# A graph attention kernel on one core: the f32 hot matrix is copied from the bf16 one by ScalarE instead of being compared a second time on VectorE

## Chip, cores and metric

The kernel runs on one core of a Trainium2 chip. The metric is the device time of that core in microseconds (us); before the change the median of three runs is 2072.1 us (2068.52 to 2072.93).

## What is computed

One layer of graph attention with a residual and a layer norm. There are 6250 nodes of 96 features, 206250 edges sorted by destination, and 8 heads of 12 features. The reference, cut to what matters:

```python
Q_h = (x @ Wq + bq).reshape(N, H, D)          # K_h and V_h in the same way
E = (edge_attr @ We + be).reshape(-1, H, D)
score = K_h[src_idx] * Q_h[dst_idx] / sqrt(D) * E
score = exp(clip(score.sum(-1, keepdims=True), -5.0, 5.0))
msg = V_h[src_idx] * score
wV = segment_sum(msg, dst_idx, num_segments=N)
Z = segment_sum(score, dst_idx, num_segments=N)
x = layernorm(x + (wV / (Z + 1e-06)).reshape(N, H * D))
```

## The kernel before

The work has three stages. A prologue projects all nodes and writes two tables to HBM, K and V of each node (`kv_table`, f32) and Q of each node as three bf16 parts (`q_table`). Then comes one long loop over 403 groups of 512 edges (4 tiles of 128 edges). A short tail handles the last rows of the output. The text of each engine is written by hand as its own program; each has a function `step(i, u)` that is called for group 12*i + u, and the engines meet only through semaphores. `exists(i, u, k)` asks whether the group k places further on is there, and `done(p, i, u, k)` is the count that a semaphore has once that group is done.

Because the edges are sorted, the destinations of one group fall into a window of 32 nodes. So the gather of Q by destination, and the sum over edges, are matmuls with a matrix of zeros and ones, 128 edges by 4 x 32 window places, called hot here. In one step for group g the engines do the following.

- GpSimd (POOL, `gather`, L435 to L442) issues four indirect DMAs, one for each tile (L439), which fetch the K and V rows of a group by source node. It has 12 slots: before group g it waits for `msg_ready` of group g-12 (L448) and for the indices of g, `idx_ready` (L436).
- SyncE loads the edge features of g+3, and the window of `q_table` with four DMAs (L380, L385).
- VectorE (DVE, from L599) first compares the window ids with the relative destinations of group g+2. It does so twice: `hot_bf` in bf16 (L607, two buffers) and `hot` in f32 (L614, four slots). Ahead of the second it waits for `sum_ps_ready` of g-2, the last reader of that slot (L613). Then it makes `msg` of g-1 (L636: V times the exponential), `prod` of g (L654: K times Q, which waits for the gather of g; L669: times E), adds the sums of g-2 into `acc` (L679), reduces to the score (L684) and clips it (L698).
- ScalarE (ACT, from L795) copies the transposed hot matrix `hot_t` of g+2 out of PSUM (L802), takes the exponential of g (L810) and copies the indices of g+12 (L770, `copy_indices`).
- TensorE (PE), in this order: E of g+1 (L901), the transpose of `hot_bf` of g+2 (L910), Q of g+1 from `hot_t` (L919, three bf16 matmuls), and the sums of g-1 from `msg` and the f32 `hot` (L931).

Once in 12 steps five steps in a row (u = 3 to 7) also finish 190 rows of output: VectorE copies `piece_acc` (L690), TensorE transposes it (L938), VectorE computes z, its reciprocal, the residual sum, the statistics and the result (L560, L563, L572, L576, L586), and ScalarE takes a square root (L790) with a table load before and after it.

Of the kernel before, what the change touches and what calls it, by code (L numbers as in the profile page):

```python
# [11 lines left out]
P = 128  # L12
TILE = 128
TILES = -(-EDGES // TILE)
GROUP_TILES = 4
# [3 lines left out]
WINDOW = 32  # L19
# [35 lines left out]
def gnn_resnorm(nc, x_tiles, x_nodes, edge_tiles, src, dst, first_dst, weights, out):  # L55
# [17 lines left out]
    ALU = mybir.AluOpType  # L73
# [9 lines left out]
    with ctx:  # L83
        def sb(name, shape, dt=fp32):
            return ctx.enter_context(nc.sbuf_tensor(name, shape, dt))

        def sem(name):
            return ctx.enter_context(nc.semaphore(name))
# [7 lines left out]
        window_ids = sb("window_ids", [P, WINDOW])  # L96
# [6 lines left out]
        rel = sb("rel", [P, TILES])  # L103
# [25 lines left out]
        hot = [sb(f"hot{s}", [P, GROUP_TILES, WINDOW]) for s in range(SLOTS)]  # L129
        hot_bf = [sb(f"hot_bf{b}", [P, GROUP_TILES, WINDOW], bf16) for b in range(2)]  # L130
# [80 lines left out]
        hot_ready = sem("hot_ready")  # L211
# [11 lines left out]
        sum_ps_ready = sem("sum_ps_ready")  # L223
# [26 lines left out]
        def exists(i, u, k=0):  # L250

            return not isinstance(i, int) or 0 <= KV_SLOTS * i + u + k < GROUPS

        def done(p, i, u, k=0):

            return p * GROUPS + i * KV_SLOTS + (u + k + 1)

        def slot(u, k=0):
            return (u + k) % SLOTS
# [5 lines left out]
        def kv_uses(i, u):  # L265

            return i + (1 if u >= X_GROUPS else 0)
# [15 lines left out]
        def piece_done(p, i, k=0):  # L283

            return p * PIECES + i + (k - 1)

        def has_piece(i):

            return not isinstance(i, int) or i >= LOOP_START

        def number_of_passes(eng):

            eng.wait_ge(passes_ready, 1)
            greatest = eng.value_load(high_i[0:1, 0:1], min_val=0, max_val=LAST_WINDOW - 1 + WINDOW)
            return eng.snap(greatest // WINDOW + 1)

        def rows_of(c, first=0, last=CHUNK):
            return slice(CHUNK * c + first, CHUNK * c + last)
# [163 lines left out]
        def _(dve):  # L462
# [133 lines left out]
            with dve.Fori(0, passes) as p:  # L596
                dve.wait_ge(windows_ready, 2 * p + 1)

                def step(i, u):  # L599
                    b = u % 2  # L600
                    piece = has_piece(i)
                    if exists(i, u, 2):

                        if exists(i, u):
                            dve.wait_ge(hot_ps_ready, done(p, i, u))
                        g = KV_SLOTS * i + (u + 2)
                        nc.vector.tensor_tensor(  # L607
                            hot_bf[b][:, :, :],
                            window_ids[:, :].unsqueeze(1).to_broadcast([P, GROUP_TILES, WINDOW]),
                            rel[:, bass.ds(GROUP_TILES * g, GROUP_TILES)].unsqueeze(2)  # L610
                            .to_broadcast([P, GROUP_TILES, WINDOW]), ALU.is_equal).then_inc(hot_bf_ready, 1)
                        if exists(i, u, -2):
                            dve.wait_ge(sum_ps_ready, done(p, i, u, -2))  # L613
                        nc.vector.tensor_tensor(  # L614
                            hot[slot(u, 2)][:, :, :],
                            window_ids[:, :].unsqueeze(1).to_broadcast([P, GROUP_TILES, WINDOW]),
                            rel[:, bass.ds(GROUP_TILES * g, GROUP_TILES)].unsqueeze(2)
                            .to_broadcast([P, GROUP_TILES, WINDOW]), ALU.is_equal).then_inc(hot_ready, 1)
                    if piece and u == PIECE_U + 1:
                        dve.wait_ge(node_ps_ready, piece_done(p, i))  # L620
                        add_z(piece_buffers, PIECE_PARTITIONS).then_inc(z_ready, 1)
# [50 lines left out]
                    if exists(i, u, -2):  # L672

                        g = KV_SLOTS * i + (u - 2)
# [59 lines left out]
        @block.scalar  # L734
        def _(act):

            def stage_a(c):
                h = c % 2
                act.wait_ge(table_ps_ready, 2 * c + 1)
                if c >= 2:  # L740
                    act.wait_ge(kv_written[h], 16 * (c // 2))
                nc.scalar.copy(kv_stage[:, h, 0:PART_A, :], banks[:, 0:PART_A, 0:2 * DIM])
                nc.scalar.copy(q_rest[:, rows_of(c, 0, PART_A), :], banks[:, 0:PART_A, 2 * DIM:3 * DIM]
                               ).then_inc(a_staged, 1)

            def high_part(c):
                act.wait_ge(a_staged, c + 1)
                act.wait_ge(b_staged, c + 1)
                if c >= Q_BUFS:
                    act.wait_ge(q_written[c % Q_BUFS], 16 * (c // Q_BUFS))  # L750
                nc.scalar.copy(q_parts[:, c % Q_BUFS, :, 0, :], q_rest[:, rows_of(c), :]).then_inc(q_high_ready, 1)

            def middle_part(c):
                act.wait_ge(q_rest_ready, c + 1)
                nc.scalar.copy(q_parts[:, c % Q_BUFS, :, 1, :], q_rest[:, rows_of(c), :]
                               ).then_inc(q_middle_ready, 1)

            def copy_flip(g):
                act.wait_ge(flip_ps_ready, g + 1)
                if g >= 1:  # L760
                    act.wait_ge(x_kv_ps_ready, g)
                nc.scalar.copy(x_flip[0:DIM, :], flip_ps).then_inc(flip_ready, 1)

            def copy_x_kv(g):
                act.wait_ge(x_kv_ps_ready, g + 1)
                nc.scalar.copy(x_kv[g][:, :, :].rearrange("p (a b) d -> p a b d", b=2), x_kv_ps
                               ).then_inc(x_kv_ready, 1)

            def copy_indices(s, g):
                nc.scalar.copy(idx[s][:, :], src_sb[:, bass.ds(GROUP_TILES * g, GROUP_TILES)]  # L770
                               ).then_inc(idx_ready, 1)

            for c in range(CHUNKS + Q_LAG + 1):
                if c < CHUNKS:
                    stage_a(c)
                if Q_LAG <= c < CHUNKS + Q_LAG:
                    high_part(c - Q_LAG)
                if 0 <= c - X_LAG - 1 < X_GROUPS:
                    copy_x_kv(c - X_LAG - 1)
                if c > Q_LAG:  # L780
                    middle_part(c - Q_LAG - 1)
                if 0 <= c - X_LAG < X_GROUPS:
                    copy_flip(c - X_LAG)
                if c == Q_LAG:
                    act.wait_ge(src_ready, 16)
                    for g in range(X_GROUPS, POOL_FIRST):
                        copy_indices(g % KV_SLOTS, g)

            def deviation(buf, n):
                return nc.scalar.activation(buf["std"][:, :], buf["mean_var"][:, :, 1], ACT.Sqrt, bias=eps[0:n, 0:1])  # L790

            passes = number_of_passes(act)
            with act.Fori(0, passes) as p:
                act.wait_ge(windows_ready, 2 * p + 1)

                def step(i, u):
                    b = u % 2
                    if exists(i, u, 2):
                        act.wait_ge(hot_ps_ready, done(p, i, u, 2))
                        if exists(i, u):  # L800
                            act.wait_ge(q_ps_ready, done(p, i, u))
                        nc.scalar.copy(hot_t[b][:, :], hot_ps[b]).then_inc(hot_t_ready, 1)  # L802
                    if has_piece(i) and u == PIECE_U + 3:
                        act.wait_ge(mean_var_ready, piece_done(p, i))
                        deviation(piece_buffers, PIECE_PARTITIONS).then_inc(std_ready, 1)
                    if exists(i, u):
                        act.wait_ge(clipped_ready, done(p, i, u))
                        if exists(i, u, -2):
                            act.wait_ge(sum_ps_ready, done(p, i, u, -2))
                        nc.scalar.activation(msg[b][:, :, DIM:MSG], clipped[b][:, :, :], ACT.Exp,  # L810
                                             scale=SCALE).then_inc(exp_ready, 1)
                    if exists(i, u) and exists(i, u, KV_SLOTS) and kv_of(i, u) is kv[u]:

                        act.wait_ge(kv_ready[u], 64 * kv_uses(i, u))
                        copy_indices(u, KV_SLOTS * i + (u + KV_SLOTS))

                all_groups(act, step, -2, GROUPS - 1)

                act.wait_ge(msg_ready, p * GROUPS + GROUPS)
                for g in range(X_GROUPS, POOL_FIRST):  # L820
                    copy_indices(g % KV_SLOTS, g)


            nc.scalar.activation(table_probe[:, :], eps[:, :], ACT.Sqrt)
            act.wait_ge(rest_moments_ready, 1)
            deviation(rest_buffers, REST_PARTITIONS).then_inc(rest_std_ready, 1)
# [163 lines left out]
```

## Time and profile before

| | us |
|---|---|
| median of three runs | 2072.1 (2068.52 to 2072.93) |
| the profiled execution's own time | 2061.11 |
| its span in the trace | 2059.3 |

| engine | busy us in the span | share |
|---|---|---|
| PE matmul | 1796.9 | 87% |
| PE weight load (beside the matmuls) | 1576.5 | 77% |
| VectorE | 1268.2 | 62% |
| ScalarE | 362.3 | 18% |
| GpSimd | 1542.2 | 75% |

The time that an engine spends on issuing a DMA or on a semaphore does not count as busy, so an engine can be occupied all the time at a busy share of 75%. The granted TensorE clock has a mean of 0.519 of full speed. The profiled execution was 11.0 us shorter than the median of the timed ones (2072.1 less 2061.11).

### The profile page before, as it was taken

The page shows a single profiled execution, that of the slowest core. Times are in us where ns is not written, and L with a number is a line of the kernel's source. Part 1 is how long each engine was busy: PE and PEld are TensorE (multiplying, and loading weights), DVE is VectorE, ACT ScalarE, POOL GpSimd, SP SyncE. Part 2 cuts the span into 40 slices and gives each one's busy share as a digit, 9 for nine tenths or more (in the row PEclk, how much of TensorE's full clock was granted, in tenths as well). Part 3 has the DMA queues.
Part 4 walks back from the last instruction along what each step waited for, and adds up shares of the span by engine and source line. Part 5 has one row for each costly group of instructions (what it writes and reads, how often), then busy time and mean ns, then how long its engine had stood idle before and what let it go on. Part 6 is the DMA issues. An engine that isn't in the chain of part 4 may idle for free.

```text
span 2059.3 us, 41234 instructions
## 1 busy us (share of the span) xinstructions
PE 1796.9 (87%) x8326; PEld 1576.5 (77%) x8326; DVE 1268.2 (62%) x3704; ACT 362.3 (18%) x1369; POOL 1542.2 (75%) x1621
## 2 busy tenths in 40 slices
PE   7599999888888888888888888888888888889886
PEld 5489998777777777777777777777777777777775
DVE  5677776656665665666656565666566665656655
ACT  3311211111111111111111111111111111111111
POOL 6777777777777777777777777777777777777775
PEclk9855555555555555555555555555555555555555
DMA  6655555444444444444444444444444444454443
GB/s 218 184 155 147 145 143 142 134 135 137 136 133 133 135 135 135 133 137 133 132 135 134 138 135 134 133 132 137 135 135 136 134 133 132 133 139 134 134 135 84
DMA packets 210712, 284.30 MB, mean 138 GB/s; under 512 B 59084, under 2 KB 142423, under 8 KB 210679
## 3 DMA queue, kind: packets, MB, share of 16 engines
q0 software_dynamic: 76864, 157.00, 27.7%
q1 hardware_dynamic: 133814, 126.94, 21.5%
q8 instruction: 11, 0.18, 0.0%
q14 instruction: 23, 0.18, 0.0%
HBM read 272.70 MB, written 11.00 MB: 138 GB/s over the span
## 4 chain that ended last, share of the span: by engine, by line
POOL 50%; issue 19%; PE 12%; DMA 8%; DVE 7%; DVEq 2%; SPq 1%; POOLq 1%; ACT 0%; ACTq 0%
POOL kv L439 50%; DMA kv<-kv_table,idx 8%; PE banks L901 4%; PE banks L931 3%; PE banks L919 2%; DVE score L684 2%; DVE msg L636 1%; PE banks L839 1%; DVEq L675 1%; DVE prod L654 1%; SPq L385 1%; DVE hot_bf L607 1%; PE banks L859 1%; POOLq L437 0%; DVE prod L669 0%
## 5 line engine op out<-in xcount | busy, mean ns | idle before, releaser
L439 POOL DMA_INDIRECT kv<-kv_table,idx x1580 | 1509.4, 955 | 491.2 <-issue 420.1
L901 PE MATMUL banks<-w_all,edge 97*128 97x96 f32 x3224 | 796.7, 428 | 162.0 <-DVE prod L669 155.7
L901 PEld LDWEIGHTS banks<-w_all,edge 97*128 97x128 f32 x3224 | 718.4, 327 | 192.9 <-issue 167.9
L931 PEld LDWEIGHTS banks<-hot,msg 128*104 128x104 f32 x3224 | 648.2, 292 | 97.6 <-issue 86.8
L931 PE MATMUL banks<-hot,msg 128*104 128x32 f32 x3224 | 593.2, 348 | 7.5 <-DVE msg L636 6.0
L654 DVE TENSOR_TENSOR prod<-kv,banks 128x384 f32<-128x384 f32 x395 | 218.2, 552 | 525.7 <-DMA kv<-kv_table,idx 523.5
L919 PE MATMUL banks<-q_diag,hot_t 128*128 128x384 bf16 x1209 | 466.2, 523 | 3.0 <-DMA q_diag<-q_table 1.3
L810 ACT ACTIVATE msg<-clipped 128x32 f32<-128x32 f32 x403 | 92.4, 229 | 1167.2 <-DVE clipped L698 1148.8
L669 DVE TENSOR_TENSOR prod<-prod,banks 128x384 f32<-128x384 f32 x403 | 221.6, 550 | 10.6
L919 PEld LDWEIGHTS banks<-q_diag,hot_t 128*128 128x128 bf16 x1209 | 160.3, 148 | 79.4 <-issue 72.4
L684 DVE TENSOR_REDUCE score<-prod 128x32 f32<-128x384 f32 x403 | 219.9, 546 | 0.1
L636 DVE TENSOR_TENSOR msg<-kv,msg 128x384 f32<-128x384 f32 x395 | 216.8, 549 | 3.2 <-ACT msg L810 3.2
L802 ACT CAST hot_t<-banks 128x128 bf16<-128x128 f32 x403 | 107.2, 266 | 482.3 <-PE banks L910 460.0
L679 DVE TENSOR_TENSOR acc<-acc,banks 104x32 f32 x403 | 75.9, 188 | 125.1 <-issue 114.6
L614 DVE TENSOR_TENSOR hot<-window_ids,rel 128x128 f32<-128x128 f32 x403 | 114.5, 284 | 37.9 <-PE banks L931 36.9
L607 DVE TENSOR_TENSOR hot_bf<-window_ids,rel 128x128 bf16<-128x128 f32 x403 | 120.0, 298 | 28.2 <-issue 17.2
L910 PE MATMUL banks<-identity_bf,hot_bf 128*128 128x128 bf16 x403 | 125.3, 311 | 10.1 <-DVE hot_bf L607 8.5
L910 PEld LDWEIGHTS banks<-identity_bf,hot_bf 128*128 128x128 bf16 x403 | 78.9, 196 | 17.0 <-DVE hot_bf L607 9.1
L698 DVE TENSOR_SCALAR clipped<-score 128x32 f32<-128x32 f32 x403 | 75.6, 188 | 12.7
L770 ACT COPY idx<-src_sb 128x4 int32 (+1 forms) x407 | 71.3, 180 | 5.4 <-DMA src_sb<-in_src 4.8
L938 PE MATMUL banks<-identity,piece_acc 104*95 104x104 f32 x64 | 21.1, 433 | 54.5 <-DVE piece_acc L690 54.5
L938 PEld LDWEIGHTS banks<-identity,piece_acc 104*95 104x95 f32 x64 | 12.7, 260 | 58.4 <-DVE piece_acc L690 58.4
(88 smaller groups left out, 395.1 us busy)
## 6 DMA issues: line engine op xcount, KB each, us to landing
edge<-in_edge_tiles SPq DMA_DIRECT2D x403, 192.0 KB, 2.6
q_diag<-q_table SPq DMA_DIRECT2D x1612, 18.0 KB
kv<-kv_table,idx POOLq DMA_INDIRECT x1580
kv_table<-kv_stage SPq DMA_DIRECT2D x10, 480.0 KB, 3.4
q_table<-q_parts SPq DMA_DIRECT2D x10, 360.0 KB, 2.5
x_buf<-in_x_tiles SPq DMA_DIRECT2D x10, 240.0 KB, 3.6
x_res<-in_x_nodes SPq DMA_DIRECT2D x32, 71.2 KB
out_nodes<-normed SPq DMA_DIRECT2D x32, 71.2 KB
```

Source lines behind the costliest of these rows:

```text
L439: nc.gpsimd.indirect_dma_start(out=kv[s][:, j, :], out_offset=None, in_=kv_table, in_offset=bass.IndirectOffsetOnAxis(ap=idx[s][:, j:j + 1 ...
L607: nc.vector.tensor_tensor(hot_bf[b][:, :, :], window_ids[:, :].unsqueeze(1).to_broadcast([P, GROUP_TILES, WINDOW]), rel[:, bass.ds(GROUP_T ...
L614: nc.vector.tensor_tensor(hot[slot(u, 2)][:, :, :], window_ids[:, :].unsqueeze(1).to_broadcast([P, GROUP_TILES, WINDOW]), rel[:, bass.ds(G ...
L636: nc.vector.tensor_tensor(msg[b1][:, :, 0:DIM].rearrange("p t (h d) -> p t h d", d=HEAD_DIM), kv_of(i, u, -1)[:, :, DIM:2 * DIM].rearrange ...
L654: nc.vector.tensor_tensor(prod[:, :, :], kv_of(i, u)[:, :, 0:DIM], q_ps[b].rearrange("p (t d) -> p t d", d=DIM), ALU.mult).then_inc(kq_don ...
L669: nc.vector.tensor_tensor(prod[:, :, :], prod[:, :, :], e_ps[b].rearrange("p (t d) -> p t d", d=DIM), ALU.mult).then_inc(kqe_done, 1)
L684: nc.vector.tensor_reduce(score[:, :], prod[:, :, :].rearrange("p t (h d) -> p (t h) d", d=HEAD_DIM), AX.X, ALU.add).then_inc(score_done, 1)
L802: nc.scalar.copy(hot_t[b][:, :], hot_ps[b]).then_inc(hot_t_ready, 1)
L901: last = nc.tensor.matmul(e_ps[b1][:, j * DIM:(j + 1) * DIM], edge[s1][:, j * TILE:(j + 1) * TILE], w_edge, start=True, stop=True)
L910: nc.tensor.matmul(hot_ps[u % 2], hot_bf[u % 2][:, :, :].rearrange("p t n -> p (t n)"), identity_bf[:, :], start=True, stop=True).then_inc ...
L919: last = nc.tensor.matmul(q_ps[b1].rearrange("p (t d) -> p t d", d=DIM), hot_t[b1][:, :], q_diag[s1][:, :, k, :], start=(k == 0), stop=(k ...
L931: last = nc.tensor.matmul(sum_ps[b1], msg[b1][:, j, :], hot[slot(u, -1)][:, j, :], start=(j == 0), stop=(j == GROUP_TILES - 1))
```

## The change

VectorE no longer makes `hot`. ScalarE copies it from `hot_bf` directly behind its copy of `hot_t` of the same group, and converts it from bf16 to f32. The wait for the last reader of the slot, `sum_ps_ready` of g-2, goes with it from VectorE to ScalarE. Since ScalarE now reads `hot_bf`, VectorE waits for `hot_ready` of group g, the copy made two steps earlier, before it writes that buffer again. TensorE's program, GpSimd's and SyncE's are as before.

```diff
                         if exists(i, u):
                             dve.wait_ge(hot_ps_ready, done(p, i, u))
+                            dve.wait_ge(hot_ready, done(p, i, u))
                         g = KV_SLOTS * i + (u + 2)
                         nc.vector.tensor_tensor(
                             hot_bf[b][:, :, :],
...
-                        if exists(i, u, -2):
-                            dve.wait_ge(sum_ps_ready, done(p, i, u, -2))
-                        nc.vector.tensor_tensor(
-                            hot[slot(u, 2)][:, :, :],
-                            window_ids[:, :].unsqueeze(1).to_broadcast([P, GROUP_TILES, WINDOW]),
-                            rel[:, bass.ds(GROUP_TILES * g, GROUP_TILES)].unsqueeze(2)
-                            .to_broadcast([P, GROUP_TILES, WINDOW]), ALU.is_equal).then_inc(hot_ready, 1)
...
                         nc.scalar.copy(hot_t[b][:, :], hot_ps[b]).then_inc(hot_t_ready, 1)
+                        if exists(i, u, -2):
+                            act.wait_ge(sum_ps_ready, done(p, i, u, -2))
+                        nc.scalar.copy(hot[slot(u, 2)][:, :, :], hot_bf[b][:, :, :]).then_inc(hot_ready, 1)
```

## Rows read from the trace of the kernel before

**Rows 1.** The profile page, part 4: share of the last-ended chain by engine.

```profile
POOL 50%; issue 19%; PE 12%; DMA 8%; DVE 7%; DVEq 2%; SPq 1%; POOLq 1%; ACT 0%; ACTq 0%
```

**Rows 2.** Timeline of GpSimd: start, duration, engine, line, operation, [idle before <- releaser]; first and last gathers.

```profile
54.58 0.94 POOL L439 DMA_INDIRECT kv<-kv_table,idx  x1 [9.99 <-issue]
...
2044.23 0.95 POOL L439 DMA_INDIRECT kv<-kv_table,idx  x1 [0.30 <-issue]
```

**Rows 3.** Groups by line and shape: busy us, mean ns | idle before us <- releasers.

```profile
L439 POOL DMA_INDIRECT kv<-kv_table,idx x1580 | 1509.4, 955 | 491.2 <-issue 420.1 <-DVE msg L636 68.0 <-ACT idx L770 3.0
L614 DVE TENSOR_TENSOR hot<-window_ids,rel 128x128 f32<-128x128 f32 x403 | 114.5, 284 | 37.9 <-PE banks L931 36.9 <-issue 1.0
L802 ACT CAST hot_t<-banks 128x128 bf16<-128x128 f32 x403 | 107.2, 266 | 482.3 <-PE banks L910 460.0 <-issue 22.2
L770 ACT COPY idx<-src_sb 128x4 int32 x360 | 64.8, 180 | 0.0
L755 ACT CAST q_parts<-acc 128x480 bf16<-128x480 f32 x10 | 5.9, 594 | 0.3 <-DVE acc L491 0.3
```

**Rows 4.** Waits: engine line <- releaser: us in total, times, longest us.

```profile
DVE prod L654 <- DMA kv<-kv_table,idx: 523.5, 342, 2.5
POOL kv L439 <- DVE msg L636: 68.0, 223, 0.3
```

**Rows 5.** Busy time of 400 us: length, PE, PEld, DVE, ACT, POOL, clock, DMA share, GB/s.

```profile
1000.00:1400.00 400.00, 349.60 (x1608) 306.80 (x1607) 243.35 (x722) 66.67 (x259) 302.94 (x319) 0.50 0.48 135
```

**Rows 6.** Timeline of a plain step in the steady stretch.

```profile
1003.09 0.95 POOL L439 DMA_INDIRECT kv<-kv_table,idx  x1 [0.30 <-issue]
1003.13 0.23 ACT L810 ACTIVATE msg<-clipped 128x32 f32<-128x32 f32 x1 [3.72 <-DVE clipped L698]
1003.14 0.29 DVE L607 TENSOR_TENSOR hot_bf<-window_ids,rel 128x128 bf16<-128x128 f32 x1
...
1003.35 0.28 DVE L614 TENSOR_TENSOR hot<-window_ids,rel 128x128 f32<-128x128 f32 x1
1003.55 0.55 DVE L636 TENSOR_TENSOR msg<-kv,msg 128x384 f32<-128x384 f32 x1
...
1005.76 0.56 DVE L654 TENSOR_TENSOR prod<-kv,banks 128x384 f32<-128x384 f32 x1 [1.66 <-DMA kv<-kv_table,idx]
```

**Rows 7.** The chain of waits: start us, us, what; its first landing of gathered rows.

```profile
334.96 2.79 DMA kv<-kv_table,idx
```

**Rows 8.** Timeline: two gathers that took longer, the second with what VectorE ran.

```profile
386.28 1.01 POOL L439 DMA_INDIRECT kv<-kv_table,idx  x1 [0.30 <-issue]
...
2009.81 0.55 DVE L636 TENSOR_TENSOR msg<-kv,msg 128x384 f32<-128x384 f32 x1
...
2010.18 1.00 POOL L439 DMA_INDIRECT kv<-kv_table,idx  x1 [0.30 <-issue]
```

**Rows 9.** Timeline: the first gather that needs a freed slot (group 20).

```profile
112.34 0.23 ACT L810 ACTIVATE msg<-clipped 128x32 f32<-128x32 f32 x1 [0.81 <-DVE clipped L698]
...
113.49 0.29 DVE L614 TENSOR_TENSOR hot<-window_ids,rel 128x128 f32<-128x128 f32 x1 [0.97 <-PE banks L931]
113.70 0.55 DVE L636 TENSOR_TENSOR msg<-kv,msg 128x384 f32<-128x384 f32 x1
...
114.54 0.95 POOL L439 DMA_INDIRECT kv<-kv_table,idx  x1 [0.30 <-DVE msg L636]
```

**Rows 10.** Timeline: the step with the square root on ScalarE.

```profile
1021.48 1.28 ACT L810 ACT_TABLE_LOAD   x1
...
1023.29 0.23 ACT L810 ACTIVATE msg<-clipped 128x32 f32<-128x32 f32 x1 [0.53 <-DVE clipped L698]
```

**Rows 11.** Timeline of the end: a `msg` behind its exponential, and the last instruction.

```profile
2044.27 0.23 ACT L810 ACTIVATE msg<-clipped 128x32 f32<-128x32 f32 x1 [5.02 <-DVE clipped L698]
...
2044.60 0.56 DVE L636 TENSOR_TENSOR msg<-kv,msg 128x384 f32<-128x384 f32 x1 [0.36 <-ACT msg L810]
...
2057.51 0.33 SPq L395 DMA_DIRECT2D out_nodes<-normed_rest  x1
```

## The prediction, made before the changed kernel was run

> **What bounds the kernel now.** I read the chain of waits first. Half of it is POOL at the gathers and another fifth is "issue"; VectorE has 7% and ScalarE none [rows 1]. PE, by contrast, has the greatest busy share, so the next view was GpSimd's own timeline. The first gather from the table starts at 54.58 us and the last, the 1580th, ends at 2044.23 + 0.95 = 2045.18 us [rows 2]. Between them lie 1580 gathers of 955 ns on average, 1509.4 us, and 491.2 us of idle time, of which 9.99 stand before the first [rows 2, 3]. So each gather but the first has 481.2 / 1579 = 0.305 us before it. That is the cost of an issue and no wait: the group of waits named after `msg` has 68.0 us in 223 cases and its longest is 0.3 [rows 4], and no gap inside the stretch is over 0.32 us. The sum closes: 1509.4 + 481.2 = 1990.6 = 2045.18 - 54.58. GpSimd runs without a break from the end of the prologue to 14 us before the end of the span. A group costs it 4 x (0.955 + 0.305) = 5.04 us, and 395 groups cost the 1990.6.
>
> The others follow. In the steady stretch PE is busy 350 of 400 us at the granted clock of 0.50, the lower of its two levels (1.2 GHz), so about 0.6 us in each 5.02 are over [rows 5]. VectorE waits in 342 steps for the gathered rows, 523.5 us in all [rows 4]; a plain step shows 1.66 us of that [rows 6]. ScalarE stood idle 3.72 us before its exponential [rows 6].
>
> Up to about 335 us VectorE is behind its rows, and the chain goes through a landing of gathered rows for the first time at 334.96 [rows 7]. GpSimd does not wait there either, so what the change gains in that part ends in VectorE's wait for rows later.
>
> **What can reach the end.** Only four things: the start of the gathers, their duration, their gaps, and the tail. The prologue does not contain the change. The tail does not either: the two last groups make no hot matrix for a group ahead, so the path from 2045.18 us to the last DMA issue at 2057.51 [rows 2, 11] stays. That leaves the gaps and the durations.
>
> **Removed on VectorE.** 403 comparisons of 284 ns, 114.5 us busy [rows 3]. They are pipelined: from the start of `hot` to that of `msg` are 1003.55 - 1003.35 = 0.20 us [rows 6], so VectorE's queue gets shorter by 403 x 0.20 = 81 us. Beside it go the 37.9 us of waiting ahead of them, 36.9 for TensorE's sums [rows 3]. None of this lies on the path: the cover is VectorE's wait for rows, 523.5 us, which should grow instead. Were that cover gone, the 81 us would count in full; that is a rival below.
>
> How much earlier does `msg` start? It also waits for the exponential. Where nothing else was in the way it began 0.10 us after the exponential's end (2044.27 + 0.23 = 2044.50, against 2044.60) [rows 11]. In the plain step the exponential ends at 1003.36, so `msg` may start at 1003.46 and not at 1003.55: 0.09 us earlier, and the other 0.11 us are given to a new wait on ScalarE [rows 6]. In steps where the comparisons begin late against the exponential, the whole 0.20 are gained.
>
> **Added on ScalarE.** 403 copies from SBUF to SBUF, bf16 to f32, 128 elements a partition. The trace has no such row of this size. The bounds are the index copy (4 elements, 180 ns) and the cast of 480 elements, 594 ns, both SBUF to SBUF [rows 3]. A straight line between them gives 180 + 124 x 414 / 476 = 288 ns at 128 elements; the nearest row is `hot_t`, the same size out of PSUM, 266 ns. I take 0.29 us: 403 x 0.29 = 117 us more busy (73 to 239 by the bounds), ScalarE then at about 479 us. The cover in a plain step is 3.72 us, more than even 0.594. In the square root step it is thin: the two table loads push the exponential, and 0.53 us were over [rows 10], more than 0.29 but not than 0.594. If it fails there, the exponential is late by under 0.1 us once in 12 groups and VectorE takes it out of its wait for rows. Nothing is exposed at the end.
>
> **The waits.** On ScalarE, the wait for the sums of g-2 stands behind the wait for the transpose of `hot_bf` of g+2. TensorE issues the sums of g-2 in step g-1 and that transpose in step g, so when the second is over the first is too: cost nothing, since queued behind it (the exponential, the index copy) see no later release. On VectorE, `hot_ready` of g is a copy made two steps, some 10 us, earlier: nothing. If either did hold, `msg` and then the release of a gather slot would stand behind it; in the steady stretch that release has about ten groups of room.
>
> It has none at one place. Group 20 is the first that needs a freed slot, and its first gather started at 114.54 with `msg` of group 8 having run from 113.70 to 114.25 [rows 9]. It was just in time. That `msg` stood behind `hot`, which had waited 0.97 us for TensorE. Without it the bound is the exponential, 112.34 + 0.23 + 0.10 = 112.67, a full 1.0 us earlier. So the release has more room, and nothing is gained, as the gap was already 0.30.
>
> **The durations of the gathers.** Of the 1580, 1419 took 0.94 or 0.95 us. 139 took 0.98 or more and together stand about 14 to 15 us above 0.945; the whole surplus is 1509.4 - 1580 x 0.945 = 16 us [rows 3]. Laid over VectorE's rows, 89 of them start while a `msg` runs, 41 while a `hot_bf` runs, and one while a `hot` runs (0.08 us). The size follows too: the gather takes longer by what is left of the VectorE instruction at the gather's start, less 0.14 us. The gather at 2010.18 started with 2009.81 + 0.55 - 2010.18 = 0.18 us left of `msg` and took 1.00, some 0.05 over [rows 8]. An instruction that starts after the gather costs it nothing: in the plain step all three do so and the gather takes 0.95 [rows 6].
>
> The Trainium skill (SBUF — State Buffer, section Who interferes with whom) says that VectorE and GpSimd share a port pair which one holds for a whole instruction, and infers that a tensor_tensor does not disturb descriptor generation, as it holds only the read side. By that inference the gathers would not move at all. The trace disagrees with that inference, as 89 of the 139 longer gathers start inside a tensor_tensor with two SBUF inputs [rows 8]; it agrees that whoever started first is not interrupted [rows 6].
>
> So `hot` itself costs GpSimd nothing worth a term; what counts is that `msg` moves. In the steady stretch 37 longer gathers start inside a `msg` that stands directly behind `hot`, the first at 386.28 and the last at 2010.18 [rows 8], 3.2 us of surplus together. Nearly all have under 0.1 us each. Moving `msg` 0.09 us earlier takes 2.6 us of the 3.2 away, moving it by 0.20 all: 3 us. The 28 longer gathers inside a `msg` behind z (2.7 us) stay, as z waits for TensorE; so do the 29 inside `hot_bf` (2.5 us). In the plain step `msg` starts 0.46 us after a gather and will at 0.37, still after it [rows 6]: no new case. In the first 335 us, where the two engines drift past each other, 23 cases cost 4.6 us; the draw is new, and I take no change, with 2 us either way.
>
> **The sum.** Path: 0 in the prologue, 0 in the gaps, -3 in durations (from -5 to +2), 0 in the tail. Against the profiled execution's own time, 2061.1 - 3 = 2058.1 us; against the median, 2072.1 - 3 = 2069.1. I say 2069 us. A measurement of this kernel can tell about 0.2%, 4.1 us, from no change, so the forecast is "same".
>
> **The rivals.**
>
> *All surplus of the gathers goes* (the phase falls well in every step, the `hot_bf` cases too): 2072.1 - 16 = 2056 us. For it: small shifts decide, and surplus comes to most cases in hundredths of a microsecond. Against it: `hot_bf` and z are not moved. Chance 0.10.
>
> *The phase falls badly; slower.* If `msg` came to start up to 0.41 us (0.55 less 0.14) before a gather in plain steps, each would cost up to 0.41, 0.2 on average. The gathers are 1.26 apart. If the steady steps fell at random, one in three (0.41 / 1.26) would meet one: 342 x 0.33 x 0.2 = 23 us instead of the 6 of today's `msg` cases, so 2089 us; if all steps fell in the middle of it, 342 x 0.2 = 68, 2134 us. It decides when `msg` of the plain step starts 0.46 us or more earlier than now. Against: 0.09 to 0.20 is all there is. For: landing times scatter, and the steps that finish output are moved by more. Chance 0.06.
>
> *VectorE is bound as well, and the 81 us come through*: 2072.1 - 81 = 1991 us. The 1.66 us of waiting for rows and GpSimd's unbroken gaps speak against it [rows 4, 6]. Chance 0.02.
>
> *The surplus has another cause than VectorE* (a coincidence of period): then nothing moves, 2072.1 us. Against it stands that the size follows the rest of `msg` case by case. This is also what the skill's inference gives. Chance 0.08.
>
> *The change does not unload VectorE*, because ScalarE's copy needs a table load of 1.28 us each time: `hot_t`'s cast takes 266 ns each of 403 times, ahead of each exponential, and waits for TensorE alone [rows 3]; even 0.29 + 2 x 1.28 would fit into 3.72 [rows 6]. It gives the same 2072 and is counted with the one before.
>
> **How the numbers follow.** The forecast case has 0.74. Within it 0.62 are within 0.2%, 0.10 faster by more (a draw of -5 or the scatter of the timed runs, 4.4 us from end to end) and 0.02 slower. With the rivals: faster 0.10 + 0.10 + 0.02 = 0.22; same 0.62 + 0.08 = 0.70; slower 0.02 + 0.06 = 0.08. The range leaves out the two faster rivals (0.12) and the slower one (0.06): from 2060, between the -5 draw and 2056 with the scatter of executions added, to 2080, halfway to 2089.
>
> **What would show it.** Right: `hot` is gone from VectorE, whose busy time is near 1154 us; ScalarE near 479 with the new copy at about 290 ns; VectorE's wait for rows up by tens of us; GpSimd's gaps still 0.30 and its first and last gathers at the same times within some us; the mean gather at 953 ns instead of 955; `msg` in a plain step about 0.1 us behind the exponential. Wrong: a gap of GpSimd over 0.32, a mean gather that moves by more than 5 ns, a wait on ScalarE's copy for the sums, an exponential that stands behind the copy in plain steps, or a path that leaves GpSimd.

## The result and the profile after

The changed kernel takes 2057.86 us (median of six runs, 2053.72 to 2061.05) against 2072.47 us before. The ratio is 0.9932 with an interval of 0.9917 to 0.9947: faster by 14.1 us, 0.68%, by the ratio, and by 14.6 us by the medians. The forecast was 2069 us and "same", with a range down to 2060.

| | before | after |
|---|---|---|
| profiled execution's own time, us | 2061.11 | 2055.30 |
| span in the trace, us | 2059.3 | 2053.4 |
| VectorE busy, us | 1268.2 | 1193.0 |
| ScalarE busy, us | 362.3 | 437.7 |
| gathers L439 busy, us | 1509.4 | 1503.1 |

The two profiled executions differ by 5.8 us only, the timed ones by 14. That gap is half of this case.

The page of the changed kernel, its busy line and its chain by engine (for before: [rows 1]):

```profile
PE 1797.7 (88%) x8326; PEld 1578.3 (77%) x8326; DVE 1193.0 (58%) x3301; ACT 437.7 (21%) x1772; POOL 1535.9 (75%) x1621
...
POOL 45%; issue 18%; PE 12%; DMA 11%; DVE 9%; DVEq 3%; POOLq 1%; ACT 1%; SPq 0%; ACTq 0%
```

GpSimd still carries the chain. The groups by line and shape, with idle time before them and its releasers (for before: [rows 3]; the lines have moved, `msg` is L630, the exponential L807, `hot_bf` L608, the new copy L799):

```profile
L439 POOL DMA_INDIRECT kv<-kv_table,idx x1580 | 1503.1, 951 | 491.2 <-issue 422.4 <-DVE msg L630 63.4 <-ACT idx L764 5.5
...
L630 DVE TENSOR_TENSOR msg<-kv,msg 128x384 f32<-128x384 f32 x395 | 217.8, 551 | 36.4 <-ACT msg L807 34.7 <-issue 1.0
...
L799 ACT CAST hot<-hot_bf 128x128 f32<-128x128 bf16 x403 | 121.7, 302 | 0.0
```

The copy costs 302 ns, 121.7 us in all, and VectorE lost 114.5 us of comparisons but is only 75 us less busy, since overlapping instructions count once. For the same reason ScalarE is 75 us busier and not 122, at 437.7 us where the prediction had 479. GpSimd's idle time is 491.2 us as before; the gathers are 6.3 us shorter. The waits for gathered rows (for before: [rows 4]) grew by 26.5 us, and those of `msg` for the exponential to 35.9 us, from 3.2:

```profile
DVE prod L648 <- DMA kv<-kv_table,idx: 550.0, 340, 2.8
DVE msg L630 <- ACT msg L807: 35.9, 39, 1.4
```

The ends of GpSimd's run in the timeline (for before: [rows 2]), and a plain step (for before: [rows 6]):

```profile
54.79 0.95 POOL L439 DMA_INDIRECT kv<-kv_table,idx  x1 [10.11 <-issue]
...
1053.90 0.95 POOL L439 DMA_INDIRECT kv<-kv_table,idx  x1 [0.30 <-issue]
1054.01 0.23 ACT L807 ACTIVATE msg<-clipped 128x32 f32<-128x32 f32 x1 [3.50 <-DVE clipped L692]
1054.08 0.29 DVE L608 TENSOR_TENSOR hot_bf<-window_ids,rel 128x128 bf16<-128x128 f32 x1
...
1054.29 0.55 DVE L630 TENSOR_TENSOR msg<-kv,msg 128x384 f32<-128x384 f32 x1
...
2038.07 0.95 POOL L439 DMA_INDIRECT kv<-kv_table,idx  x1 [0.30 <-issue]
```

Here `msg` starts 0.21 us after `hot_bf` instead of 0.41, and 0.39 us after the gather instead of 0.46. The last gather starts 6.2 us sooner. Below, "surplus" is the sum of the gathers' durations over 0.945 us each, as in the prediction: 16.3 us before, 1503.1 - 1493.1 = 10.0 us after.

### The profile page after: what moved, and what is told of

Read it like the earlier page. It is cut to its first block, busy times and chain, and to the rows that moved or that the text cites. A ratio compares the mean times of both kernels' runs of the same rounds, so it can differ in the third digit from the quotient of the medians.

```text
span 2053.4 us, 41667 instructions
## 1 busy us (share of the span) xinstructions
PE 1797.7 (88%) x8326; PEld 1578.3 (77%) x8326; DVE 1193.0 (58%) x3301; ACT 437.7 (21%) x1772; POOL 1535.9 (75%) x1621
## 4 chain that ended last, share of the span: by engine, by line
POOL 45%; issue 18%; PE 12%; DMA 11%; DVE 9%; DVEq 3%; POOLq 1%; ACT 1%; SPq 0%; ACTq 0%
POOL kv L439 45%; DMA kv<-kv_table,idx 11%; PE banks L898 5%; PE banks L928 3%; PE banks L916 2%; DVE score L678 2%; DVE msg L630 2%; DVEq L669 2%; DVE prod L648 2%; PE banks L836 1%; DVE hot_bf L608 1%; PE banks L856 1%; DVE prod L663 1%; DVE acc L673 0%; POOLq L437 0%
## 5 line engine op out<-in xcount | busy, mean ns | idle before, releaser
L439 POOL DMA_INDIRECT kv<-kv_table,idx x1580 | 1503.1, 951 | 491.2 <-issue 422.4
L807 ACT ACTIVATE msg<-clipped 128x32 f32<-128x32 f32 x403 | 92.5, 229 | 1040.7 <-DVE clipped L692 997.3
L630 DVE TENSOR_TENSOR msg<-kv,msg 128x384 f32<-128x384 f32 x395 | 217.8, 551 | 36.4 <-ACT msg L807 34.7
L663 DVE TENSOR_TENSOR prod<-prod,banks 128x384 f32<-128x384 f32 x403 | 221.6, 550 | 10.6
L608 DVE TENSOR_TENSOR hot_bf<-window_ids,rel 128x128 bf16<-128x128 f32 x403 | 118.4, 294 | 51.0 <-issue 18.4
L799 ACT CAST hot<-hot_bf 128x128 f32<-128x128 bf16 x403 | 121.7, 302 | 0.0
```

What stands on the lines that cost most here:

```text
L439: nc.gpsimd.indirect_dma_start(out=kv[s][:, j, :], out_offset=None, in_=kv_table, in_offset=bass.IndirectOffsetOnAxis(ap=idx[s][:, j:j + 1 ...
L608: nc.vector.tensor_tensor(hot_bf[b][:, :, :], window_ids[:, :].unsqueeze(1).to_broadcast([P, GROUP_TILES, WINDOW]), rel[:, bass.ds(GROUP_T ...
L630: nc.vector.tensor_tensor(msg[b1][:, :, 0:DIM].rearrange("p t (h d) -> p t h d", d=HEAD_DIM), kv_of(i, u, -1)[:, :, DIM:2 * DIM].rearrange ...
L663: nc.vector.tensor_tensor(prod[:, :, :], prod[:, :, :], e_ps[b].rearrange("p (t d) -> p t d", d=DIM), ALU.mult).then_inc(kqe_done, 1)
L799: nc.scalar.copy(hot[slot(u, 2)][:, :, :], hot_bf[b][:, :, :]).then_inc(hot_ready, 1)
```

## The experiments

The theories: **A**, gathers that start while VectorE runs an instruction with two operands in SBUF are held until it ends, and the change takes such cases away; **B**, in executions that the first trace does not show, GpSimd waits for the first freed slot, and the change frees it earlier. Each ratio is to the kernel before, timed beside the run; that kernel's median lay between 2070.1 and 2074.5 us.

### A second look at the kernel before

No edit.

> The kernel before, unchanged, for a second profiled execution beside the timed ones. The first profiled execution took 2061.1 us and the timed ones 2068.5 to 2073.1, so 11 us lie in something that the first trace does not show. Theory A (surplus of the gathers): all executions have the same gaps of 0.30 us on GpSimd, and the 11 us are gathers that start inside a msg or hot_bf; a trace of a 2072 us execution would show a mean gather of 962 ns instead of 955. Theory B (room at the first freed slots): in the longer executions the granted clock falls earlier, msg of group 8 is late, and GpSimd has a gap of some us before group 20. If this profile comes out at 2061 again it tells the two apart only by the spread of the clock. Time: same as before, ratio 1.000 within 0.002.

It took 2076.35 us, ratio 1.0005 (0.9996 to 1.0014), and the profiled execution 2074.72 us. So this trace, unlike the first one, is of a typical execution. Its granted clock, and GpSimd's and VectorE's timeline; the columns of the windows are as in [rows 5]:

```profile
80.00:100.00 20.00, 17.09 (x78) 14.69 (x78) 10.03 (x27) 1.92 (x8) 15.12 (x17) 0.50 0.62 167
```

```profile
57.19 0.95 POOL L439 DMA_INDIRECT kv<-kv_table,idx  x1 [12.97 <-issue]
...
121.86 2.00 PE L901 MATMUL banks<-w_all,edge 97*128 97x96 f32 x8
...
122.30 0.55 DVE L636 TENSOR_TENSOR msg<-kv,msg 128x384 f32<-128x384 f32 x1
...
123.62 0.94 POOL L439 DMA_INDIRECT kv<-kv_table,idx  x1 [5.28 <-DVE msg L636]
```

```profile
L439 POOL DMA_INDIRECT kv<-kv_table,idx x1580 | 1515.5, 959 | 499.1 <-issue 422.8 <-DVE msg L636 69.3 <-ACT idx L770 7.0
```

Against the first trace of the same kernel: the gathers start 2.6 us later (57.19 against 54.58 [rows 2]), there is a gap of 5.28 us instead of 0.30 before group 20, and the gathers are 6.1 us longer (surplus 22.4 us). 2.6 + 5.0 + 6.1 = 13.7 us, which is the difference of the two executions (2074.72 - 2061.11 = 13.6). Both theories hold a part. The clock stands at 0.50 already between 80 and 100 us here, and stood at 0.79 in that window of the first trace; the first steps of the loop then run at TensorE's pace of 4.15 us a group, and `msg` of group 8 ends at 122.85 instead of 114.25.

[rows 9] names the wrong gather. The gathers from the table begin with group 8, four to a group, so group 20 begins with the 49th. The one at 114.54 in the first trace is the 48th, the last of group 19; the first of group 20 is the next:

```profile
115.80 0.95 POOL L439 DMA_INDIRECT kv<-kv_table,idx  x1 [0.30 <-issue]
```

Where GpSimd waited, its gather started 0.77 us after the end of that `msg` (122.85 to 123.62). In the first trace `msg` ended at 114.25, so group 20 could have started at 115.02, and 0.78 us were to spare.

### The change in the first 24 groups alone, and in the rest alone

```diff
+        def in_first(i):
+            return isinstance(i, int) and i < LOOP_START
...
+                        if in_first(i):
+                            if exists(i, u, -2):
+                                act.wait_ge(sum_ps_ready, done(p, i, u, -2))
+                            nc.scalar.copy(hot[slot(u, 2)][:, :, :], hot_bf[b][:, :, :]).then_inc(hot_ready, 1)
```

The second kernel has `if not in_first(i)` in that place. VectorE keeps the second comparison in the steps where ScalarE doesn't copy.

> ScalarE's copy replaces the second comparison only in the first 24 groups, written out ahead of the loop; from group 26 on VectorE compares twice as before. Theory B (room for the first freed slots, which are needed at group 20, inside this part): the timed gain stays nearly whole, some 9 to 14 us, 2058 to 2063 us. Theory A (surplus of the gathers over all groups): 24 of 403 steps can save no more than about 1 us, 2071 us.

> The reverse: VectorE compares twice in the first 24 groups, ScalarE copies from group 26 on. Theory A: nearly the whole gain, 2058 to 2060 us. Theory B: only the part that the two traces show in the gathers, 2 to 6 us of gain, 2066 to 2070 us.

First 24 groups alone: ratio 0.9978 (0.9968 to 0.9988), 4.6 us. The rest alone: 0.9942 (0.9929 to 0.9955), 12.0 us. Together 16.6, the whole change 14.1 with an interval of 11 to 17: the parts add up. Theory A expected 1 us of the first part and had nearly 5; theory B expected 2 to 6 us of the second and had 12. Their gathers, in this order:

```profile
L442 POOL DMA_INDIRECT kv<-kv_table,idx x1580 | 1513.7, 958 | 490.6 <-issue 417.4 <-DVE msg L642 66.2 <-ACT idx L778 7.0
```

```profile
L442 POOL DMA_INDIRECT kv<-kv_table,idx x1580 | 1503.7, 952 | 500.1 <-issue 422.5 <-DVE msg L642 70.9 <-ACT idx L776 6.7
```

Surplus 20.6 and 10.6 us against 22.4 in the typical trace of before: the loop part takes 11.8 us of surplus, which is as much as its whole timed gain. What it does not take is the gap, which was even longer than in the kernel before:

```profile
125.09 0.94 POOL L442 DMA_INDIRECT kv<-kv_table,idx  x1 [6.93 <-DVE msg L642]
```

The trace of the first part alone says little about the gap: its execution was an untypical one (2064.98 us against a median of 2070.25, a mean clock of 0.84 between 80 and 100 us) and had none.

### The second comparison behind msg

```diff
-                        if exists(i, u, -2):
-                            dve.wait_ge(sum_ps_ready, done(p, i, u, -2))
-                        nc.vector.tensor_tensor(
-                            hot[slot(u, 2)][:, :, :],
...
                             ALU.mult).then_inc(msg_ready, 1)
...
+                    if exists(i, u, 2):
+                        if exists(i, u, -2):
+                            dve.wait_ge(sum_ps_ready, done(p, i, u, -2))
+                        nc.vector.tensor_tensor(
+                            hot[slot(u, 2)][:, :, :],
...
```

> The kernel before with VectorE's second comparison moved behind msg: nothing goes to ScalarE and VectorE does the same work, but msg starts as early as in the changed kernel. If the gain comes from msg being earlier (against the gathers, theory A, or for the freed slots, theory B) it appears here too: 2058 to 2063 us. If it comes from VectorE's shorter queue (prod earlier too), this gives 2070 to 2073 us. An exponential that no longer stands behind a copy could make it a little better than the changed kernel.

2091.44 us, ratio 1.0083 (1.0070 to 1.0096), slower by 17 us. VectorE's work is that of before and `msg` is as early as in the changed kernel, so neither expectation held. Two of the twelve kinds of step show why. This is the first:

```profile
1210.10 0.29 DVE L607 TENSOR_TENSOR hot_bf<-window_ids,rel 128x128 bf16<-128x128 f32 x1
...
1210.31 0.34 DVE L572 TENSOR_TENSOR y<-attn,x_res 95x192 f32<-95x192 f32 x1
...
1210.47 1.67 POOL L439 DMA_INDIRECT kv<-kv_table,idx  x1 [0.30 <-issue]
1210.57 0.55 DVE L629 TENSOR_TENSOR msg<-kv,msg 128x384 f32<-128x384 f32 x1
1211.04 0.28 DVE L642 TENSOR_TENSOR hot<-window_ids,rel 128x128 f32<-128x128 f32 x1
```

The gather started 0.18 us before the end of `y`, and it was held through `y`, `msg` and `hot`: 1.67 - 0.945 = 0.72 us, and `hot` ends 0.85 us after the gather's start, less 0.14 is 0.71. There are 25 longer gathers inside `y`, 17.3 us of the total surplus of 42.0 (1535.1 us of gathers). In the step behind z, 30 gathers that start under `msg` are held through the reciprocal of z and `hot` as well, 13.3 us, where the second trace of before has 28 and 3.5 us in that step. It is theory A's mechanism, at places that I hadn't looked at.

A following instruction does not always lengthen the hold. In the same trace this gather, under a `msg` with `hot` behind it without a gap, was held only to the end of `msg` (1.24 us, 0.30 over; 0.42 us of `msg` were left):

```profile
353.92 0.55 DVE L629 TENSOR_TENSOR msg<-kv,msg 128x384 f32<-128x384 f32 x1
354.05 1.24 POOL L439 DMA_INDIRECT kv<-kv_table,idx  x1 [0.30 <-ACT idx L771]
354.39 0.28 DVE L642 TENSOR_TENSOR hot<-window_ids,rel 128x128 f32<-128x128 f32 x1
```

In both traces of before, nearly all longer gathers under a `hot_bf` with `hot` behind it without a gap (38 of 39, 29 of 32) were held to the end of `hot_bf` alone. What makes the difference is open. "Earlier" by itself gains nothing; what counts is which instruction lies over the start of a gather.

### A spare comparison in the changed kernel

```diff
+                        nc.vector.tensor_tensor(
+                            hot_spare[slot(u, 2)][:, :, :],
+                            window_ids[:, :].unsqueeze(1).to_broadcast([P, GROUP_TILES, WINDOW]),
...
```

> The changed kernel, with a second comparison put back on VectorE at its old place, into spare slots that nothing reads and without the wait for TensorE's sums. ScalarE still makes the hot matrix. The spare comparison is extra work. Theory A (in the loop the gain is that msg starts earlier against the gathers): the gathers' surplus returns in the steps u = 1 and u = 10, 6 to 8 us of it, and the time goes to 2064 to 2068 us; the gathers' sum rises from about 1504 to 1510 or more. Rival (the gain is ScalarE's part or the moved wait, not VectorE's timing): 2058 us as the changed kernel. If VectorE's 0.2 us a step were all on the path: 2058 + 81 = 2139 us.

Ratio to before 0.9974 (0.9962 to 0.9987), 2065.5 us; the changed kernel has 0.9932, so the spare comparison costs 0.42%, 9 us. Gathers:

```profile
L440 POOL DMA_INDIRECT kv<-kv_table,idx x1580 | 1511.1, 956 | 496.5 <-issue 431.8 <-DVE msg L636 57.7 <-ACT idx L770 7.0
```

Surplus 18.0 instead of 10.0 us, 8 us more, as theory A says. In the steady stretch the gathers of the groups at u = 1 and u = 10 hold 10.0 us of it, against 1.3 in the changed kernel. VectorE does 81 us more and the time moves by 9: the work isn't on the path, its place is.

The early steps tell the wait and the work apart. The spare comparison is there, the wait for TensorE's sums is not:

```profile
119.98 0.56 DVE L636 TENSOR_TENSOR msg<-kv,msg 128x384 f32<-128x384 f32 x1 [0.94 <-ACT msg L813]
...
121.31 0.94 POOL L440 DMA_INDIRECT kv<-kv_table,idx  x1 [2.85 <-DVE msg L636]
121.35 2.00 PE L904 MATMUL banks<-w_all,edge 97*128 97x96 f32 x8
```

`msg` of group 8 starts 1.37 us ahead of TensorE's next E matmuls, where the second trace of before has it 0.44 us behind them (122.30 against 121.86), and the gap is 2.85 us instead of 5.28. The gathers start at nearly the same time in the two (57.01 and 57.19), and in both the clock is at 0.50 from 80 us on.

### Six slots of the f32 hot matrix

```diff
-        hot = [sb(f"hot{s}", [P, GROUP_TILES, WINDOW]) for s in range(SLOTS)]
+        hot = [sb(f"hot{s}", [P, GROUP_TILES, WINDOW]) for s in range(6)]
...
-                            dve.wait_ge(sum_ps_ready, done(p, i, u, -2))
+                            dve.wait_ge(sum_ps_ready, done(p, i, u, -4))
```

> The kernel before with six slots of the f32 hot matrix instead of four, so that VectorE's wait for TensorE's sums ahead of the second comparison is for group g-4 and is always over; both comparisons stay on VectorE. Theory B (of the gain, the part of the first 24 groups is the release of the first freed slots, held up by that wait): msg of group 8 is about 1 us earlier, the gap before group 20 shorter by that, and the early gain of 4 us comes wholly or for the most part: 2070 to 2073 us. The surplus in the loop stays (sum of the gathers 1513 to 1516 us). Rival (the 0.2 us of work in each of the early steps make the early gain, not the wait): no change, 2074 us.

Ratio 0.9974 (0.9963 to 0.9984), 5.4 us faster with both comparisons still on VectorE. `msg` of group 8 again stands ahead of TensorE's E matmuls, and the gap before group 20 is again 2.85 us:

```profile
118.91 0.56 DVE L636 TENSOR_TENSOR msg<-kv,msg 128x384 f32<-128x384 f32 x1 [0.88 <-ACT msg L810]
...
120.24 0.94 POOL L439 DMA_INDIRECT kv<-kv_table,idx  x1 [2.85 <-DVE msg L636]
120.48 2.00 PE L901 MATMUL banks<-w_all,edge 97*128 97x96 f32 x8
```

With the spare comparison this shows that the shorter gap comes from the wait that `msg` no longer stands behind, not from the 0.2 us of work. The gap is only a part of what this run gained. The edit acts on all steps, and between the profiled executions (2074.72 and 2067.18) 2.4 us are the gap, 4.0 the surplus (18.4 instead of 22.4 us, where I had expected it to stay) and 1.1 an earlier start of the gathers. Why the surplus fell wasn't tested.

### The exponential out of PSUM

```diff
+        exp_ps = [banks[:, b, TILE:TILE + 32].rearrange("p (t h) -> p t h", h=HEADS) for b in range(2)]
...
-                            msg[b1][:, :, DIM:MSG].unsqueeze(3).to_broadcast([P, GROUP_TILES, HEADS, HEAD_DIM]),
+                            exp_ps[b1].unsqueeze(3).to_broadcast([P, GROUP_TILES, HEADS, HEAD_DIM]),
...
+                        nc.scalar.activation(exp_ps[b], clipped[b][:, :, :], ACT.Exp,
+                                             scale=SCALE).then_inc(exp_ps_ready, 1)
```

> The kernel before, but ScalarE takes the exponential twice, first into free columns of PSUM, then into SBUF as before; VectorE's msg reads the exponential from PSUM, so it has one operand in SBUF instead of two. Everything else, the second comparison too, stays. Theory A in its stronger form (a gather waits for a VectorE instruction with two SBUF operands, above all msg): the 15 to 16 us of surplus inside msg go, the gathers' sum falls from 1515 to about 1500 us, and the time to 2058 to 2062 us, about as good as the change itself. Rival (the gathers are held by any VectorE instruction that runs at their start, or by msg's write): the surplus stays, 2074 us or some more for the second exponential.

> The same edit on the changed kernel: copy of hot on ScalarE and msg with its exponential out of PSUM. Theory A: what is left of the surplus inside msg, 6 to 7 us, goes; the gathers' sum falls from 1504 to about 1497 us and the time from 2058 to 2051 to 2053 us. It should beat both kernels. Rival: ScalarE's longer program (copy and two exponentials, 0.23 us each) delays the early steps, so that the gap before group 20 grows by 1 to 3 us and part is given back, 2054 to 2058 us.

On the kernel before: 2054.60 us, ratio 0.9917 (0.9898 to 0.9935), 15.5 us gained by the medians without taking any work from VectorE. On the changed one: 2052.05 us, 0.9912 (0.9896 to 0.9929), 18.1 us under before. The intervals of the two overlap widely. The gathers of the first, and one that starts inside a `msg`:

```profile
L441 POOL DMA_INDIRECT kv<-kv_table,idx x1580 | 1496.5, 947 | 499.2 <-issue 424.2 <-DVE msg L638 70.1 <-ACT idx L772 4.9
```

```profile
388.50 0.55 DVE L638 TENSOR_TENSOR msg<-kv,banks 128x384 f32<-128x384 f32 x1
...
388.84 0.94 POOL L441 DMA_INDIRECT kv<-kv_table,idx  x1 [0.30 <-issue]
```

The `msg` here is as long as before (0.55 us). 75 gathers start while it has more than 0.17 us left, and none of them is longer for it; in the second trace of before there are 108 such gathers and 99 are longer. The one at 388.84 had 0.21 us of `msg` left. Surplus 3.4 us instead of 22.4. That settles theory A in its strong form for `msg`: it is the second operand in SBUF that holds the gather. The traces of before hold the same contrast. `prod` (K times Q, and times E), as long as `msg` but with one operand in PSUM, lay in the same way over 149 gathers of the first trace and 145 of the second, and none is longer. Two operands are not the only thing that holds: the copy `piece_acc`, with one operand in SBUF, held a few gathers by 0.04 to 0.08 us.

The gap is untouched by this, 5.53 us before group 20:

```profile
123.11 0.95 POOL L441 DMA_INDIRECT kv<-kv_table,idx  x1 [5.53 <-DVE msg L638]
```

The second kernel has 2.7 us of surplus left (1495.8 us) and a gap of 4.10 us.

### A second look at the changed kernel

No edit.

> The changed kernel, unchanged, for a profiled execution with a lower clock in its prologue (its first trace had none). Both theories together, with the kernel before in its second trace (2074.7 us, gathers 1515.5 us, gap of 5.28 us before group 20) as the measure: gathers 1503 to 1505 us (11 us less), and if the clock falls before 100 us, a gap before group 20 that is about 1.8 us smaller than in the kernel before at the same start of the gathers, as msg starts 1.8 us earlier against TensorE's step. Time 2056 to 2061 us.

2057.24 us, ratio 0.9939 (0.9915 to 0.9963). The profiled execution took 2054.54 us. Gathers, and GpSimd at group 20:

```profile
L439 POOL DMA_INDIRECT kv<-kv_table,idx x1580 | 1500.8, 950 | 493.3 <-issue 425.4 <-DVE msg L630 60.9 <-ACT idx L764 7.0
```

```profile
56.43 0.94 POOL L439 DMA_INDIRECT kv<-kv_table,idx  x1 [12.31 <-issue]
...
117.43 0.95 POOL L439 DMA_INDIRECT kv<-kv_table,idx  x1 [0.30 <-issue]
```

Surplus 7.7 us, and no gap at group 20. The clock had a mean of 0.75 between 80 and 100 us, so this is no measure for the gap at 0.50; the expected gap was not seen. Against the typical trace of before (2074.72) the 20.2 us of difference are 14.7 in gathers, 5.0 in the gap and 0.8 in the start of the gathers, less 0.3 in the tail. The 5.0 are not all due to the change, as the clocks differed, and this execution is itself 2.7 us under its median.

### Ten groups gathered in the prologue

```diff
-X_GROUPS = 8
+X_GROUPS = 10
```

On the changed kernel with the exponential out of PSUM.

> The changed kernel with the exponential out of PSUM, and ten instead of eight groups whose rows are gathered in the prologue, while GpSimd waits for the tables (10 us idle there). GpSimd then has two groups less to gather behind the tables, 8 x 1.25 = 10 us. If GpSimd's unbroken run is all that sets the end: 2052 - 10 = 2042 us. Theory B (the first freed slot is now needed at group 22, at the same time as group 20 before, and msg of group 10 instead of 8 must be done by then, two groups of 4.15 us later): the gap there grows by about 8 us, to 12, and the time is 2049 to 2052 us.

2053.84 us, ratio 0.9926 (0.9903 to 0.9949), against 2052.05 and 0.9912 without the edit: no gain. There are 8 gathers less, 10 us of GpSimd's run, and all of it came back as a wait:

```profile
130.24 0.94 POOL L441 DMA_INDIRECT kv<-kv_table,idx  x1 [14.00 <-DVE msg L632]
```

14.0 us instead of 4.10, a growth of 9.9; theory B had said about 8. The first freed slot is a real bound of the early part.

## Why the prediction was wrong

**The bound was right, the execution was not the typical one.** "GpSimd runs without a break" held in the trace it was read from. The median execution is 11 us longer, and the prediction carried its -3 over by adding 11 us to both ends ("against the median, 2072.1 - 3") without asking where they lie. The second trace of before says where: a later start of the gathers, a gap before group 20, and 6 us more surplus. The last two are things that the change acts on: the surplus in both pairs of traces, the gap where there is one.

**The step on the first freed slot failed.** It said that `msg` of group 8 comes "a full 1.0 us earlier" and "nothing is gained, as the gap was already 0.30". The first half was too small. The second trace of before has `msg` at 122.30, 0.44 us after TensorE's next E matmuls (121.86). The changed kernel has it 1.38 us ahead of them:

```profile
111.62 0.27 ACT L796 CAST hot_t<-banks 128x128 bf16<-128x128 f32 x1 [3.55 <-PE banks L907]
...
111.78 0.30 ACT L799 CAST hot<-hot_bf 128x128 f32<-128x128 bf16 x1
...
111.98 0.23 ACT L807 ACTIVATE msg<-clipped 128x32 f32<-128x32 f32 x1
...
112.24 0.62 DVE L630 TENSOR_TENSOR msg<-kv,msg 128x384 f32<-128x384 f32 x1 [1.14 <-ACT msg L807]
...
113.62 2.00 PE L898 MATMUL banks<-w_all,edge 97*128 97x96 f32 x8
```

That is 1.8 us more room. The second half held only for the execution that was read, where the slot was ready in time. "It was just in time" was a misreading, of the last gather of group 19 for the first of group 20: 0.78 us were to spare, and in the typical execution the slot came 5 us late. The prediction took a margin read from one execution for that of all. The changed kernel itself was not traced in an execution with the clock at 0.50 from 80 us on. The nearest is the kernel with the spare comparison, where `msg` stands at the same place and the gap is 2.4 us shorter than in before. With the 11.8 us of surplus that the loop part took, that makes 14.2 us, an estimate that fits the measured 14.1.

The rows also show a cover that failed: in the early steps the exponential stands directly behind the new copy (111.98, no idle time before it), and `msg` waits 1.14 us for it. The prediction had looked at the plain and the square root step for that, not at the steps where TensorE sets the pace. With six slots and no copy `msg` stands 1.57 us ahead of TensorE instead of 1.38, so the failed cover took about 0.2 us of that room.

**The duration term was mis-sized.** -3 us was forecast. Between the two first traces it was -6.3 (1509.4 to 1503.1), between the two second ones -14.7 (1515.5 to 1500.8). The term was the one that carries most of the gain, so its size is the main miss. Its mechanism was right: the cases at u = 1 and u = 10 went, those behind z stayed. By my laying the gathers over VectorE's rows, the steady cases inside `msg` cost 5.9 us before, 4.5 after and 11.2 in the second trace of before. Two more statements of that step missed. The first 335 us were put at "no change": there 23 cases inside `msg`, 4.6 us, became 8 cases, 1.8 us. And "so do the 29 inside `hot_bf`" stay: 41 cases in all became 14, 3.5 us became 1.1. Why those went wasn't tested.

**What held.** VectorE's 81 us are not on the path: with the spare comparison they came back and the time rose by 9 us. Its wait for rows grew by 26.5 us only; `msg`'s wait for the exponential grew by 32.7. The price of the copy was 302 ns for 288. The two moved waits cost nothing visible, 0.8 us in all on VectorE. The tail did not move: from the last gather to the end of the span are 2059.3 - 2044.23 = 15.1 us before and 2053.4 - 2038.07 = 15.3 after. The Trainium skill's inference (SBUF — State Buffer, section Who interferes with whom) that a tensor_tensor leaves descriptor generation alone was weighed against the rows and given up; the exponential out of PSUM confirms the rows, 75 gathers under a `msg` with one operand in SBUF and none longer. The same section's rule that two operands in SBUF are what claims the shared read side fits that run.

**The rivals.** "All surplus goes", 2056 us at a chance of 0.10, was nearest in time, but not in kind: 10 us of the surplus stayed. The phase that falls badly was real, as the comparison behind `msg` shows with 17 us; there it was two steps that finish output, not the plain step.

## What to carry to other kernels

Where GpSimd issues indirect DMAs without a break, count which VectorE instructions with two operands in SBUF lie over the start of a gather; moving one operand to PSUM was worth as much (a ratio of 0.9917) as taking a comparison away (0.9932); the intervals overlap. Before a sum is made against a trace, compare its time with the median, and if they differ, ask which waits stand at or near zero in that trace: these can count in the others. And a moved instruction is neither good nor bad by its time alone, so look at each kind of step for what it will lie over, the rare ones too.

## What was not expected of the hardware

A gather that starts under an instruction of VectorE with two operands in SBUF is held to the end of that instruction, and in some steps through what follows it: 1.24 us instead of 0.945 under `msg`, 1.67 us under `y`, `msg` and `hot`. A gather that starts under a `msg` of the same length with one operand in PSUM takes 0.94. Executions of the same kernel differed in when the granted clock went from 2.4 to 1.2 GHz: a mean of 0.79 between 80 and 100 us in one trace and 0.50 in another. With it they differed in a gap of 5 us on GpSimd, whose gathers take 0.94 to 0.95 us at either level of the clock.
